# New queue orders in a two-layer decoder, and no unread matrix products before the first layer's last rank

**Trace summary.** The page is one execution under the profiler, slowest core; times in us unless marked ns, Lnnn a source line. Parts: engine busy times, 40 slices in busy tenths (PEclk is TensorE's granted clock), DMA queues, the critical chain, the costliest instruction groups (busy, mean ns, idle before and its releaser), DMA issues.

```text
span 737.3 us, 20644 instructions
## 1 busy us (share of the span) xinstructions
PE 660.9 (90%) x7818; PEld 505.3 (69%) x7818; DVE 560.3 (76%) x2024; ACT 419.6 (57%) x1407; POOL 206.6 (28%) x213
## 2 busy tenths in 40 slices
PE   5877999999999899998988988999999999999986
PEld 2445577777777777787867966666666666666664
DVE  1236788988988998997766557888887888888753
ACT  3757677767777776773211224555555555555542
POOL 5322333333333314423453142222222222211100
PEclk9968899999999999999899998999999999999999
DMA  9675455545555544602422110000001111100000
GB/s 349 259 272 178 155 179 169 184 136 177 176 169 172 182 169 157 219 13 81 188 100 65 47 33 10 9 12 12 16 13 14 15 14 15 12 6 6 6 5 7
DMA packets 48722, 73.82 MB, mean 100 GB/s; under 512 B 2912, under 2 KB 43360, under 8 KB 45937
## 3 DMA queue, kind: packets, MB, share of 16 engines
q1 hardware_dynamic: 45585, 63.44, 24.9%
q0 software_dynamic: 2320, 5.18, 3.3%
q10 hardware_dynamic: 720, 3.88, 1.3%
HBM read 32.45 MB, written 38.47 MB: 96 GB/s over the span
## 4 chain that ended last, share of the span: by engine, by line
PE 54%; DVE 27%; issue 7%; ACT 6%; DMA 4%; POOL 1%; SPq 0%; DVEq 0%; ACTq 0%
PE bank L566 45%; DVE k L1698 5%; PE bank L632 3%; PE bank L719 3%; DVE sc L1317 3%; ACT kbd L1233 1%; DVE nmxb L1386 1%; DVE kbd L1790 1%; DMA rel_dram<-rext 1%; DVE k L1676 1%; DMA rel<-rel_dram 1%; DVE early L1395 1%; DVE k L1682 1%; DVE x_all L1364 1%; DMA xT_ld<-xT 1%
## 5 line engine op out<-in xcount | busy, mean ns | idle before, releaser
L1085 ACT ACTIVATE sc<-sc,nmxa 128x128 f32<-128x128 f32 x256 | 98.7, 390 | 4.9 <-DVE nmxa L1317 4.9
L505 POOL TENSOR_TENSOR early<-early,recb 128x616 f32<-128x616 f32 x32 | 38.9, 1218 | 167.9 <-DVE recb L1410 167.9
L1317 DVE CUSTOM_DVE_ANT_0 sc<-bank,rel 128x128 f32<-128x128 f32 x256 | 55.3, 286 | 14.1 <-PE bank L566 12.1
L1085 ACT ACTIVATION_READ_ACCUMULATOR sc<-sc,nmxa 128x1 f32 x256 | 48.6, 190 | 0.0
L482 POOL TENSOR_TENSOR rext<-rext,ones 128x1008 f32<-128x1008 f32 x16 | 29.9, 1869 | 61.6 <-ACT rext L1063 61.5
L541 POOL TENSOR_TENSOR oTb<-x_all,row_sb 128x128 f32<-128x128 f32 x16 | 7.3, 457 | 140.3 <-DVE pTa L1719 140.3
L1063 ACT ACTIVATE rext<-bank 128x512 f32<-128x512 f32 x64 | 34.8, 608 | 20.3 <-PE bank L566 20.3
L1129 ACT ACTIVATE pTb<-bank 77x512 f32<-77x512 f32 x64 | 34.2, 588 | 20.8 <-PE bank L566 20.8
L1698 DVE TENSOR_TENSOR k<-bank,k_sb 128x512 f32<-128x512 f32 x64 | 41.0, 681 | 5.2 <-PE bank L566 5.1
L566 PE MATMUL bank<-k,xdT 128*128 128x512 f32 x96 | 43.8, 592 | 0.0
L632 PE MATMUL bank<-k_sb,sc 128*128 128x128 f32 x256 | 36.9, 292 | 4.4 <-issue 3.5
(11 more groups left out here) (280 smaller groups left out, 1835.4 us busy)
## 6 DMA issues: line engine op xcount, KB each, us to landing
rel_dram<-rext SPq DMA_DIRECT2D x16, 2040.0 KB, 7.7
rel<-rel_dram SPq DMA_DIRECT2D x16, 960.0 KB, 5.1
rext<-w_up SPq DMA_DIRECT2D x1, 1792.0 KB, 8.8
rel<-w_down SPq DMA_DIRECT2D x1, 1792.0 KB, 12.9
wb<-w_b ACTq DMA_DIRECT2D x1, 1604.0 KB, 16.8
xT_ld<-xT SPq DMA_DIRECT2D x16, 64.0 KB, 7.6
x_all<-x ACTq DMA_DIRECT2D x1, 1024.0 KB, 12.2
rel<-rel_dram SPq DMA_DIRECT2D x16, 64.0 KB, 5.1
```

The costliest lines, as they stand in the source:

```text
L505: G.tensor_tensor(pB[:, part, :], pB[:, part, :], recb[:, part].unsqueeze(2).broadcast_to([P, 8, C]), ALU.mult).then_inc(b_even, 1)
L1085: last = A.activation(sc[:, h, :], sc[:, h, :], ACT.Exp, bias=nmxa[:, h:h + 1], scale=-1.0, accum_out=suma[:, h:h + 1])
L1317: last = V.tensor_tensor_reduce(out=sc[:, h, :], in0=bank[i][:, a * P:(a + 1) * P], in1=rel[:, t % 2, h, :], scale=-1.0, scalar=FAR, op0=A ...
```

**Starting point.**

| what | value |
|---|---|
| time, median of 3 runs | 736.79 us |
| the profiled execution: its time, its span | 739.09 us, 737.3 us |
| PE, DVE, ACT, POOL busy over the span | 90%, 76%, 57%, 28% |
| PE, DVE busy in 200 to 240 us | 39.41 and 35.57 of 40.00 us |
| PE, DVE busy in 280 to 320 us | 38.12 and 37.37 of 40.00 us |
| PE, DVE busy in 360 to 390 us | 26.42 and 20.33 of 30.00 us |
| PE, DVE busy in 560 to 700 us | 128.53 and 117.41 of 140.00 us |
| unread products before the rank of group 13 and 14 | from 375.55 us, 2.40 us, then PE waits 1.04 us |
| unread products before the rank of batch 15 | from 379.69 us, 2.40 us, then PE waits 1.15 us |

**Computes.**

```python
x = _layernorm(x + _L0_attn_ref(x, ...))             # 16 heads of 8, relative positions
x = _layernorm(x + _L0_xattn_ref(x, ctx_1024, ...))  # 16 heads of 64 over the context
x = _layernorm(x + _L0_ffn_ref(x, ...))              # 7 experts and a no-op, top 2, 256 rows each
x = _layernorm(x + _L1_attn_ref(x, ...))             # gated, decaying causal attention
x = _layernorm(x + _L1_xattn_ref(x, ctx_1024, ...))  # 16 heads of 8 over the context
x = _layernorm(x + _L1_ffn_ref(x, ...))              # quantised, with a convolution of width 3

# in _L0_ffn_ref: which rows an expert gets depends on all rows before them
logits = jnp.einsum('bsh,eh->bse', x, router_w) + router_b
weights_flat = jax.nn.softmax(logits, axis=-1).reshape(n_tok, n_exp)
topk_vals, topk_idx = jax.lax.top_k(weights_flat, TOP_K)
sorted_indices = jnp.argsort(-expert_mask, axis=0)[:cap]
inputs = x_flat[used_idx] * sorted_mask...
h = jax.nn.relu(jnp.einsum('ceh,ehi->cei', inputs, experts_inter))
out = jnp.einsum('cei,eih->ceh', h, experts_out) * in_w[..., None]
```

**Change tried.** All queue lists are replaced. In the rounds most lists are rotated and a few neighbours change places (PE: `b_t0` before `a_t1`, `b_x` before `b_lg`, `b_r` before `b_out`; ACT: `a_e2` before the `b_e` entries, `b_ln` before `r_a` and `a_t0`; DVE: `b_norm` at the end of the round). In the tail, `b_lg:14` stands before `b_out:15` on PE, and `r_s:14` before `b_norm:15` on DVE. Five groups of unread products, 24 in all, are gone; the 15 between the last rank and the experts stay.

```diff
      "pe": (...
-            "b_out:14 b_r:13 b_t0:15 b_lg:13 b_t1:15 b_t2:15 b_t3:15 r_rank:12 b_v0:15 b_v1:15 b_r:14 "
-            "b_out:15 b_lg:14 b_r:15 b_lg:15 r_rank:14 r_rank:15").split(),
+            "b_out:14 b_r:13 b_t0:15 b_lg:13 b_t1:15 b_t2:15 b_t3:15 r_rank:12 b_v0:15 b_v1:15 b_r:14 "
+            "b_lg:14 b_out:15 b_r:15 b_lg:15 r_rank:14 r_rank:15").split(),
     "dve": (...
-            "b_ag:15 b_norm:15 r_s:14 r_p0:14 b_lg:15 r_p1:14 r_a:15 r_s:15 r_b:14 r_p0:15 "
-            "r_p1:15 r_b:15 r_rows:14 r_c:14 r_a:11 r_n:14 r_c:10 r_w:14 r_rows:15 r_c:15 r_w:15 r_w:11 r_w:6 r_b:11"
+            "b_ag:15 r_s:14 b_norm:15 v0:15 r_p0:14 b_lg:15 r_a:15 r_w:11 r_p1:14 "
+            "r_s:15 r_b:14 r_p0:15 r_p1:15 r_b:15 r_rows:14 r_c:14 r_n:14 r_w:14 r_rows:15 r_c:15 r_b:11 r_w:15"
@@ b_values
-                    if t == B - 2 and j == 0:
-                        idle(3, 6)
@@ b_r
-                if t == B - 1:
-                    idle(3, 5)
@@ b_lg
-                if t == B - 2:
-                    idle(3, 3)
@@ rank (batches 14 and 15)
-                if t >= B - 2:
-                    idle(3, 5)
```

More of the change, by code:

```diff
@@ L90 @@
 ORDER1 = {
-    "pe": ("b_t2:-1 b_t3:-1 a_s:2 b_q b_s0 a_v:1 b_s1 keys:2 a_qkv:4 b_v0:-1 b_v1:-1 a_out:1 b_out:-1 b_r:-2 "
-            "rel_last:4 v0 rel:4 b_lg:-2 b_x:1 a_t0:2 a_t1:2 r_rank:-3 b_t0 a_t2:2 a_t3:2 b_t1").split(),
[3 rows of a table removed]
-            "r_n:-5 v0:-1 r_s:-3 a_t1:1 r_rows:-4 r_c:-4").split(),
-    "act": ("b_qlo:2 a_e0:4 a_e1:4 b_e0:2 b_e1:2 a_v:3 a_qkv:6 a_e2:4 a_e3:4 keys:4 b_e2:2 b_e3:2 b_r a_ln:3 v0:2 "
-            "rel0:6 rel1:6 b_x:3 rel2:6 r_a rel3:6 a_t0:4 b_ln:1 a_t2:4 b_t0:2 b_t2:2").split(),
+    "pe": ("b_s0 a_v:1 b_s1 a_qkv:4 b_v0:-1 b_v1:-1 a_out:1 b_r:-2 keys:2 b_out:-1 rel_last:4 v0 rel:4 b_x:1 b_lg:-2 "
+            "a_t0:2 b_t0 a_t1:2 r_rank:-3 a_t2:2 a_t3:2 b_t1 b_t2 b_t3 a_s:3 b_q:1").split(),
[3 rows of a table added]
+            "r_rows:-4 r_c:-4 a_t3:1 r_s:-3 b_norm:-2").split(),
+    "act": ("a_v:3 b_e0:2 a_qkv:6 b_e1:2 b_e2:2 b_e3:2 a_e3:4 b_r keys:4 a_ln:3 v0:2 rel0:6 b_x:3 rel1:6 rel2:6 "
+            "rel3:6 b_ln:1 r_a a_t0:4 a_t2:4 b_t0:2 b_t2:2 b_qlo:3 a_e0:5 a_e1:5 a_e2:5").split(),
     "pool": "b_n0:1 b_n1:1 r_send:-9 rel_fill:5".split(),
-    "sp": "store_rel:6 load_rel:6 lend:3".split(),
+    "sp": "load_rel:6 lend:3 store_rel:7".split(),
 }
@@ L104 @@
 TAIL1 = {
[3 rows of a table removed]
-            "b_out:15 b_lg:14 b_r:15 b_lg:15 r_rank:14 r_rank:15").split(),
[11 rows of a table removed]
-            "r_p1:15 r_b:15 r_rows:14 r_c:14 r_a:11 r_n:14 r_c:10 r_w:14 r_rows:15 r_c:15 r_w:15 r_w:11 r_w:6 r_b:11").split(),
[3 rows of a table added]
+            "r_rank:14 r_rank:15").split(),
[11 rows of a table added]
+            "r_s:15 r_b:14 r_p0:15 r_p1:15 r_b:15 r_rows:14 r_c:14 r_n:14 r_w:14 r_rows:15 r_c:15 r_b:11 r_w:15").split(),
     "act": "b_r:14 r_a:14 b_ln:15 b_r:15 r_a:15".split(),
@@ L126 @@
 ORDER2 = {
-    "pe": ("f_turn:-2 d_x:1 v1 e_out:-1 d_qk:1 e_x d_gv:1 e_q f_down:-2 d_rank:1 e_s f_x:-1 f_up:-1 e_nm d_s01:1 "
-            "e_st d_s3:1 e_inj d_v:1 d_out:1 e_v").split(),
[3 rows of a table removed]
-            "e_m3:1 d_k:2 f_clamp d_m0:2 d_m1:2 d_m2:2").split(),
-    "act": ("e_e1 e_e2 d_v:1 e_e3 c_ln:2 d_ln:1 e_v d_x:2 d_ln2:1 f_turn:-1 e_x:1 e_ln d_gates:2 e_q:1 f_ln:-1 f_x "
+    "pe": ("v1 e_out:-1 d_qk:1 e_x d_gv:1 e_q f_down:-2 d_rank:1 e_s f_x:-1 f_up:-1 e_nm d_s01:1 e_st d_s3:1 e_inj "
+            "d_v:1 d_out:1 e_v d_x:2 f_turn:-1").split(),
[3 rows of a table added]
+            "e_m1:1 e_m2:1 e_m3:1 d_k:2 f_clamp").split(),
+    "act": ("e_e1 e_e2 d_v:1 e_e3 c_ln:2 d_ln:1 e_v d_x:2 d_ln2:1 f_turn:-1 e_x:1 e_ln d_gates:2 e_q:1 f_x f_ln:-1 "
             "d_sig:2 e_nm:1 f_exp f_sig e_e0:1").split(),
-    "pool": "d_fade:1 gather:4 d_res:2 e_res:1".split(),
-    "sp": "f_store:-2".split(),
+    "pool": "e_res:3 d_res:4 gather:7 d_fade:5".split(),
+    "sp": "f_store:-1".split(),
 }
```

**Predicted.** The prediction took TensorE, busy 38 to 39 of every 40 us, to bound the first layer's rounds, and saw savings only at that layer's end: 736.8 - 3.1 + 0.8 = 734.5 us, range 729.5 to 739.5.

**Effect.** The kernel now needs 0.87% more time.

The changed kernel took 744.64 us (median of 10 runs, 739.0 to 747.02), the kernel before 737.55 us (10 runs, 735.45 to 739.07). The ratio is 1.0087, 95% interval 1.0059 to 1.0115: slower by about 0.9%. The profiled execution of the changed kernel took 740.89 us with a span of 739.1 us, and that of the kernel before 739.09 us with 737.3 us, so the two profiles show 1.8 us of the 7.1 us between the medians.

The account below looks back on a forecast made before the run.

Parts of the forecast that it names:

- The new queue orders in the rounds: First layer's rounds, TensorE busy 38 to 39 of every 40 us: a few tenths of a microsecond per round either way, counted zero.
- the second layer: After the first layer: the new queue orders change too little there as well, counted as zero.
- The removed products and the moved softmax: End of the first layer, 350 to 396 us: 1.8 + 0.7 + 0.6 = 3.1 us come off.
- the clock gives 0.8 back: End of the first layer: slower keys and kept products add 2.3 and 1.8 us; a wait hides 3.3, leaving 0.8 us.
- The group of 2.86 us: Unread products at 351.86 us, delaying values VectorE copies ahead of the last softmax sum: removal saves 0.7 us.
- The group of 2.19 us: Unread products at 369.85 us, between the last output projection and the logits VectorE waits for: removal saves about 1.8 us.
- TensorE will be at 1.2 GHz when the new keys start: End of the first layer: without the unread products the clock is at the lower level, costing the keys 2.3 us more.
- 1.8 us for part of the kept unread products: The fifteen kept products after the new keys (6.64 us): part of them at the lower clock, 1.8 us more.
- The strongest way to a slower kernel: Clock low over all keys and kept products: 2.3 + 6.6 less 3.3 hidden, 5.6 against 3.1 us, giving 739.3 us.

**Why the prediction was wrong.**

The forecast was 734.5 us, with a range from 729.5 to 739.5; the changed kernel took 744.64 us, above the range.

**The main cause.** The change moved one VectorE operation, the norm that ends the first layer's cross-attention (128x128, from one SBUF tile to another), to the end of VectorE's round. There it runs beside GpSimd's two fills of the relative-position tile (1.87 and 1.90 us) and is held: it took up to 4.38 us in place of 0.34, and each held norm ended within 0.1 us of the end of a GpSimd instruction. The copies behind it came late, and TensorE waited 3.98 us behind the longest hold and 2.43 us behind the next. With this one entry put back and everything else as changed, the kernel took 731.32 us in place of 744.64; with this one entry moved in the kernel before, it took 748.68 us in place of 736.62. With the norm early and a second scalar operation of its shape in the late place the kernel took 741.12 us, with a 0.41 us maximum there 730.98 us. So it is the kind of operation beside GpSimd's work that costs, not the place in the order or the wait in front of it.

The Trainium skill, page "SBUF — State Buffer", section "Who interferes with whom", says that VectorE and GpSimd have one pair of SBUF ports in common, locked by one of them for a whole instruction; that `tensor_scalar` can take that pair when its operands meet the conditions, and that `tensor_reduce` on trn2 never contends for it. The traces agree on the two operations: the scalar operation took up to 4.37 us, the reduction 404 to 410 ns in all twelve cases. On the length of a hold they agree in most cases, and the longest one went past the end of a GpSimd instruction (below).

**"The new queue orders in the rounds can give back only a few tenths per round, I count them as zero."** This step failed, twice over. The diff showed a norm moved to the round's end, and the times of GpSimd's fills were in the trace of before, but the operation was costed as 0.34 us wherever it stands. The busy time of VectorE's norms between 60 and 345 us rose from 9.9 to 18.8 us. The orders were no zero on the good side either: with the norm early the changed kernel took 731.32 us, 5.3 us less than the kernel before. The prediction also counted the second layer as zero. From the loads of the experts' rows to the end the changed kernel took 0.95 us more, but two kernels with the same code there (the kernel before with and without the 24 unread products) differ by 3.0 us, so nothing can be told from it.

**"The removed products and the moved softmax take 3.1 us off the end of the layer, the clock gives 0.8 back."** The sign was right, by luck. From TensorE's scores of the last batch, just ahead of the first removed group, to the loads of the experts' rows the profiled execution went from 42.32 to 38.73 us, 3.6 us less against the 2.3 forecast. The removed products were not the reason. With them back and the new orders kept the stretch took 38.00 us; with them taken from the kernel before alone it took 42.95 us. So the orders of the tail saved 4.2 to 4.3 us, and the missing products cost 0.6 to 0.7; each figure is from one execution of each kernel. Taken from the kernel before alone, the unread products made no difference to the whole that can be told (735.88 us, ratio 0.9988, 0.9956 to 1.002).

Two terms of that sum show how. The group of 2.86 us in front of the last values was taken to give 0.7 us back. Without it TensorE waited for VectorE instead, and the output projection behind it took 3.78 us in the kernel before and 3.45 us in the changed one, in place of 2.05. The group of 2.19 us behind the last output projection was taken to give 1.8 us back. In the old orders that is about right: from the end of the projection to VectorE's addition it was 2.2 us with the group and 0.25 without. In the new orders the logits of batch 14 stand ahead of that projection, and the distance is 0.04 us even with the group back.

**"TensorE will be at 1.2 GHz when the new keys start; 2.3 us more for them, 1.8 us for part of the kept unread products."** The first half held: granted clock 0.57 in 380 to 390 us, the keys took 4.07 us in place of 2.32. The second did not: the thirty instructions took 6.64 us as before, with a granted clock of 1.00 in 389 to 395 us. At the last output projection it was the other way round: the kernel before ran it at half clock (3.79 us), the changed kernel at the full one (2.05 us).

**The strongest way to a slower kernel was named as a clock that stays down, 739.3 us.** The clock was the wrong suspect: with the unread products back the kernel still took 743.21 us.

**What stays open.** The profiled execution of the changed kernel (740.89 us) is 3.8 us below its median, and the traces explain only what it shows. Over the kernel's executions the longer ones had a lower mean granted clock: 0.971 to 0.975 in the four from 739.0 to 741.4 us, 0.957 to 0.964 in the eight from 743.2 to 747.0 us. The kernel before has this too, on a smaller scale: 0.983 in its two executions of 731.05 and 731.75 us, 0.970 to 0.972 in those above 738 us of the same rounds. Putting the norm early brings the median to 731.3 with a spread of 2.7 us, so most of this part goes away with the held norm too. That longer holds leave TensorE idle and lower its clock in more places in those executions is argued from the 3.06 us behind the 3.98 us wait, not shown. No run took GpSimd's fills away: that they do the holding is read from the ends that coincide. The maximum differs from the norm in more than its type (it writes 2 columns, and reads no mean and deviation of each row), and the runs do not say which of these frees it.

**What to carry to other kernels.**

When an order changes on VectorE, look at what GpSimd runs beside the new place. An operation with SBUF on both sides and no second tensor (here `tensor_scalar`) can be held until a GpSimd instruction ends, and at times over several of them; a reduction was not. In a profile the hold is booked as busy time, and shows as one group whose maximum is many times its normal length (4375 ns for 334) and whose median is above it (546 ns), with ends that fall on those of GpSimd instructions. So read the minimum, median and maximum of such a group before costing it at its mean. An unread product kept for the clock is worth an experiment by itself: here 24 of them moved the clock from 0.57 to 1.00 in a stretch and the time by nothing that could be told.

**What the runs showed that I had not expected.**

Most holds are short and end with the GpSimd instruction that runs when the norm comes, even when the next one follows at once. In the changed kernel ten of the sixteen norms met a fill. Eight of them took 0.55 or 1.18 us and ended 0.08 to 0.09 us after the first fill, while the second went on for another 1.8 us. One of them, timeline of the changed kernel, DVE and POOL:

```profile
98.50 0.55 DVE L1356 TENSOR_SCALAR x_all<-y_b,mv_b,rstd_b 128x128 f32<-128x128 f32 x1
```

```profile
97.09 1.87 POOL L482 TENSOR_TENSOR rext<-rext,ones 128x1008 f32<-128x1008 f32 x1 [0.80 <-ACT rext L1055]
98.92 1.89 POOL L489 TENSOR_TENSOR rext<-rl,ones 128x1024 f32<-128x1024 f32 x1
```

The norm that began at 251.29 us, 0.04 us into the second fill, was held for 1.93 us to the end of that one. The norm that began at 296.69 us, during a scatter of 0.97 us, sat through that and both fills, which follow each other with no gap above 0.02 us; its 4.38 us are what was left of those three instructions. With the norm late in the old orders one norm also sat through the change from the first fill to the second (2.91 us, from 302.69 us). Why these two were not let go at the end of the first instruction, as the eight were, no run shows. Nor does every scatter hold a norm: the one at 277.77 us took 0.34 us beside a scatter.

A VectorE operation with two SBUF inputs can be held as well. In the kernel before, the softmax's last product of the first routing group took 1.61 us and ended at 255.34 us, when GpSimd's first fill ended (255.26), not the second (257.11). Timeline of the kernel before, DVE and POOL:

```profile
253.73 1.61 DVE L1466 TENSOR_TENSOR lg<-lg,r_n 128x64 f32<-128x64 f32 x1
```

```profile
253.39 1.87 POOL L482 TENSOR_TENSOR rext<-rext,ones 128x1008 f32<-128x1008 f32 x1 [1.36 <-ACT rext L1063]
255.22 1.89 POOL L489 TENSOR_TENSOR rext<-rl,ones 128x1024 f32<-128x1024 f32 x1
```

So the kernel before already paid for such a meeting. In the changed kernel the same product began at 251.14 us and took 0.23.

TensorE's clock can be at half while PE counts as busy throughout: in the kernel before it was 0.50 from 365 to 371 us with 6.00 of 6.00 us busy. Ahead of it, from 361 to 363.5 us, lay a gap of 0.83 us and products of 32 to 40 columns.
